# Cross-attention and quantised feed-forward: guard products contract 64 rounded rows on alternating halves of TensorE's array, with all orders redone

**Profile.** How to read it: one execution, slowest core, us unless ns; L and a number is a source line. 1 busy time by engine, 2 the same in 40 slices (tenths; PEclk the granted TensorE clock), 3 DMA queues, 4 the chain that set the end, 5 groups by cost and what they waited for, 6 DMA issues and landing times.

```text
span 96.5 us, 1739 instructions; the slowest of 8 cores (95.0 to 96.5 us)
## 1 busy us (share of the span) xinstructions
PE 93.5 (97%) x563; PEld 60.0 (62%) x563; DVE 76.8 (80%) x221; ACT 57.9 (60%) x122; POOL 52.9 (55%) x72
## 2 busy tenths in 40 slices
PE   4969999999999999999999999999799999999998
PEld 1313466546776588875778876568697455566563
DVE  1268898999999689957698799999989889954940
ACT  0544186898768848648937537354839697265500
POOL 7888308299500498998007783889598300039200
DMA  2999981000005899000000000000000000000023
GB/s 25 270 225 236 236 370 54 0 0 0 10 0 180 246 262 388 10 14 0 0 0 0 0 0 0 0 7 0 0 0 3 0 7 0 0 0 0 0 109 109
DMA packets 2810, 6.66 MB, mean 69 GB/s; under 512 B 498, under 2 KB 1138, under 8 KB 2418
## 3 DMA queue, kind: packets, MB, share of 16 engines
q1 hardware_dynamic: 2226, 5.78, 19.8%
q10 hardware_dynamic: 576, 0.79, 3.3%
HBM read 6.04 MB, written 0.52 MB: 68 GB/s over the span
## 4 chain that ended last, share of the span: by engine, by line
PE 78%; DVE 14%; DMA 4%; issue 2%; ACT 1%
PE U L1264 14%; PE G L1127 11%; PE U L1157 10%; PE A L1072 8%; PE G L1264 5%; DMA c_rows<-c 4%; PE B L1110 3%; PE B L1113 3%; PE B L1111 3%; DVE V L784 3%; PE B L1114 3%; PE A L1236 2%; PE G L1139 2%; PE A L1157 2%; DVE nmq L752 2%
## 5 line engine op out<-in xcount | busy, mean ns | idle before, releaser
L1127 PE MATMUL G<-Ek,cT 128*65 128x512 f32 x32 | 16.3, 592 | 0.0
L1264 PE MATMUL U<-warm 128*128 128x512 bf16 x63 | 16.0, 379 | 0.0
L1157 PE MATMUL U<-Mblk,Eq 128*128 128x130 f32 x112 | 15.3, 279 | 0.5 <-DVE V L784 0.5
L1157 PEld LDWEIGHTS U<-Mblk,Eq 128*128 128x128 f32 x112 | 14.0, 190 | 1.7 <-issue 0.9
L750 DVE TENSOR_REDUCE nmk<-A 128x1 bf16<-128x512 f32 x16 | 10.9, 684 | 2.3 <-PE A L1072 2.3
L482 ACT ACTIVATE Eq<-B 128x512 f32<-128x512 f32 x16 | 9.2, 596 | 5.6 <-PE B L1114 5.3
L482 ACT ACTIVATE Ek<-B 128x512 f32<-128x512 f32 x16 | 9.2, 593 | 4.7 <-PE B L1111 4.7
L1264 PE MATMUL G<-warm 128*128 128x512 bf16 x24 | 9.9, 549 | 1.3 <-DVE magic L898 1.3
L752 DVE TENSOR_REDUCE nmq<-A 128x8 bf16<-128x512 f32 x16 | 10.6, 676 | 0.3 <-PE A L1072 0.2
L1072 PE MATMUL A<-cS,wkS 128*128 128x512 f32 x16 | 10.1, 652 | 0.8 <-DVE cS L718 0.8
L1264 PEld LDWEIGHTS U<-warm 128*128 128x128 bf16 x63 | 6.1, 98 | 6.3 <-issue 1.1
(11 more groups left out here) (175 smaller groups left out, 202.2 us busy)
## 6 DMA issues: line engine op xcount, KB each, us to landing
fw_raw<-w SPq DMA_DIRECT2D x1, 1024.0 KB, 8.3
c_rows<-w SPq DMA_DIRECT2D x1, 1024.0 KB, 7.8
ffn_rows<-rowsB SPq DMA_DIRECT2D x1, 1024.0 KB, 10.5
c_rows<-c SPq DMA_DIRECT2D x4, 128.0 KB, 6.6
x_rows<-x SPq DMA_DIRECT2D x4, 128.0 KB, 6.8
xr<-xg SPq DMA_DIRECT2D x2, 256.0 KB, 8.2
cT<-ctxT SPq DMA_DIRECT2D x1, 390.0 KB, 7.2
wk_raw<-wk ACTq DMA_DIRECT2D x1, 256.0 KB, 3.0
```

What stands on the lines that cost most here:

```text
L1127: last = pe.matmul(G[0:KK, :], cT[:, b, j, :], Ek[b % 2][:, j, :], start=j == 0, stop=j == NJ - 1)
L1157: last = pe.matmul(bank[:, q * UW:q * UW + MW], Eq[b][:, q, j * P:(j + 1) * P], Mblk[b % 2][:, q, :], start=True, stop=True)
L1264: pe.matmul(bank[:, 0:512], warm[:, 0:P], warm[:, :], start=True, stop=True)
```

**Old kernel.**

| | before |
|---|---|
| median of 3 runs | 98.08 us (98.02 to 98.5) |
| span of the profiled execution, slowest core | 96.5 us |
| device time of the profiled execution | not recorded; only its span is |
| spans of the 8 cores | 95.0 to 96.5 us |
| granted TensorE clock | 1.000 on every core |
| busy: TensorE, VectorE, ScalarE, GpSimd | 97%, 80%, 60%, 55% |
| keep_warm products in the profiled core | 87 |

**Task.**

```python
# x, ctx: (32, 64, 512): 64 channels (c) by 512 positions (n); 8 heads of 64
q = layernorm(x, axis=-1)
qh = einsum('bcn,oc->bon', q, Wq).reshape(b, 8, 64, 512)
kh = einsum('bcn,oc->bon', ctx, Wk).reshape(b, 8, 64, 512)
vh = einsum('bcn,oc->bon', ctx, Wv).reshape(b, 8, 64, 512)
qh = softmax(qh, axis=-2) * SCALE         # over the 64 channels of a head
kh = softmax(kh, axis=-1)                 # over the 512 positions
context = einsum('bhdn,bhen->bhde', kh, vh)
out = einsum('bhde,bhdn->bhen', context, qh)
out = einsum('bcn,oc->bon', out.reshape(b, 512, 512), Wo) + bo
x = x + out / norm(out, axis=1) * g * sqrt(64)
# then x + FFN(layernorm(x)): two int8-fake-quantised 512x512 linears with a GELU between
```

**Change tried.** The guard products contract only the 64 rounded rows. Even guards use rounded copies on partitions 0 to 63 (`cA`, `qA`), odd guards those on partitions 64 to 127 (`cS`, `qS`, whose rounded and low halves have traded places). Guards wait for the rounded copies alone. The lists of all engines are reordered, with guards in pairs one directly behind the other; the number of keep_warm products goes from 87 to 50: 10, 2, 4, 5 and 3 in the start, 26 in the tail. The extracts below leave most of the reordered lists out.

```diff
@@ c_lo
-                pool.wait_ge(c_hi[b], 1)
-                pool.tensor_tensor(cS[b][C:P, :], cin[b][0:C, :], cS[b][0:C, :].bitcast(F32), ALU.subtract).then_inc(pool_done, 1)
+                pool.wait_ge(c_again_a[b], 1)
+                pool.tensor_tensor(cS[b][0:C, :], cin[b][0:C, :], cA[b][0:C, :].bitcast(F32), ALU.subtract).then_inc(pool_done, 1)
@@ prep_c
-                act.activation(cS[b][0:C, :], cin[b][0:C, :], ACT.Copy).then_inc(c_hi[b], 1)
+                act.activation(cS[b][C:P, :], cin[b][0:C, :], ACT.Copy).then_inc(c_hi[b], 1)
@@ guard
-                if n == 0:
-                    pe.wait_ge(c_lo0_v if b == 0 else pool_done, 1 if b == 0 else pool_at(f"c_lo{b}"))
+                half = slice(n % 2 * C, (n % 2 + 1) * C)
+                if n < 2:
                     pe.wait_ge(wk_hi_a, 1)
-                if n == 4:
-                    pe.wait_ge(q_lo0_v if b == 0 else pool_done, 1 if b == 0 else pool_at(f"q_lo{b}"))
+                    pe.wait_ge((c_again_a, c_hi)[n][b], 1)
+                elif n in (4, 5):
                     pe.wait_ge(wq_hi_a, 1)
-                lhsT, rhs = (wkS[:, cols], cS[b][:, :]) if n < 4 else (qS[b][:, cols], wqS[:, :])
+                    pe.wait_ge((q_again_a, q_hi)[n - 4][b], 1)
+                c, q = ((cA, qA), (cS, qS))[n % 2]
+                lhsT, rhs = (wkS[half, cols], c[b][half, :]) if n < 4 else (q[b][half, cols], wqS[half, :])
                 pe.matmul(guard_bank(i), lhsT, rhs, start=True, stop=True).then_inc(guard_t, 1)
@@ TensorE's list, start
             guard(0, 0)
+            guard(0, 1)
             keep_warm("start", 2)
-            guard(0, 1)
+            guard(0, 2)
+            guard(0, 3)
             keep_warm("start", 4)
-            guard(0, 2)
-            keep_warm("start", 3)
-            guard(0, 3)
-            keep_warm("start", 1)
+            k_row(0)
+            keep_warm("start", 5)
             a_products()
-            keep_warm("start", 1)
-            k_row(0)
-            keep_warm("start", 3)
-            keep_warm("head", 3)
             logits(0, 0)
@@ VectorE's list, start
+            wk_lo0()
             c_lo0()
+            maximum(0, 0)
+            maximum(0, 1)
             input_stats(0)
+            maximum(0, 2)
             input_moments(0)
-            rsqrt("p0", "w")
-            maximum(0, 0)
-            rsqrt("p0", "seed")
-            maximum(0, 1)
-            rsqrt("p0", "s", "q1", "q2", "r")
-            maximum(0, 2)
-            rsqrt("p0", "y")
+            maximum(0, 3)
+            rsqrt("p0", "w", "seed", "s", "q1", "q2", "r", "y")
             input_shift("p0")
-            maximum(0, 3)
-            wk_lo0()
```

More of the change, by code:

```diff
@@ L554, in _ @@
             act.dma_start(wo_raw[:, :, :], woT).then_inc(wo_in, 16)
+            wk_hi()
+            c_again(0)
             prep_c(0)
[L556 to L561, removed]
+            c_again(1)
             k_row(0)
             wq_hi()
+            q_again(0)
+            prep_q(0)
             exp(0, 0)
             exp(0, 1)
+            prep_c(1)
+            prep_c(2)
+            c_again(2)
+            a_copy(0)
             exp(0, 2)
-            c_again(2)
-            q_again(0)
-            prep_c(2)
+            a_copy(1)
+            q_again(1)
+            exp(0, 3)
+            q_rows(0)
             prep_q(1)
[L571 to L574, removed]
             kv_copy(0)
@@ L577, in _ @@
             exp(0, 5)
+            c_again(3)
             exp(0, 6)
+            exp(0, 7)
+            prep_c(3)
             k_row(1)
-            exp(0, 7)
             exp(1, 0)
-            c_again(3)
             exp(1, 1)
+            q_rows(1)
             exp(1, 2)
-            q_again(1)
             exp(1, 3)
-            q_rows(1)
+            q_again(2)
+            exp(1, 4)
             prep_q(2)
-            q_again(2)
+            exp(1, 5)
             kv_copy(1)
-            scales_copy(0)
-            exp(1, 4)
-            exp(1, 5)
             k_row(2)
+            q_again(3)
             exp(1, 6)
-            prep_q(3)
             exp(1, 7)
@@ L600, in _ @@
             exp(2, 2)
-            q_rows(2)
-            q_again(3)
+            prep_q(3)
             exp(2, 3)
             square(0)
-            weight_copy(0, 0)
-            exp(2, 4)
             inverses_copy(0)
             kv_copy(2)
+            q_rows(2)
+            exp(2, 4)
             exp(2, 5)
-            k_row(3)
+            scales_copy(0)
             exp(2, 6)
             exp(2, 7)
+            k_row(3)
+            square(1)
             exp(3, 0)
             exp(3, 1)
-            square(1)
             exp(3, 2)
             exp(3, 3)
+            variance(0)
+            kv_copy(3)
             q_rows(3)
-            kv_copy(3)
-            variance(0)
             exp(3, 4)
@@ L624, in _ @@
             exp(3, 7)
-            weight_copy(0, 1)
-            weight_copy(1, 0)
+            gelu_table()
+            diagonal(0, 0)
+            weight_copy(0, 0)
             first_round(0)
             square(2)
-            diagonal(0, 0)
+            weight_copy(0, 1)
             square_last()
@@ L632, in _ @@
             transposed(0, 0, 1)
-            weight_copy(1, 1)
-            gelu_table()
+            weight_copy(1, 0)
             first_gelu()
             variance(1)
-            scales_copy(1)
+            weight_copy(1, 1)
             first_round(1)
+            inverses_copy(1)
             diagonal(1, 0)
-            inverses_copy(1)
             transposed(1, 0, 0)
+            transposed(0, 1, 0)
+            transposed(0, 1, 1)
             diagonal(0, 1)
-            transposed(0, 1, 0)
             gelu_half(0)
             gelu_half(1)
-            transposed(0, 1, 1)
             diagonal(1, 1)
+            scales_copy(1)
             transposed(1, 1, 0)
@@ L716, in c_lo0 @@
             def c_lo0():
[L717 to L718 removed]
+                dve.wait_ge(c_again_a[0], 1)
+                dve.tensor_tensor(cS[0][0:C, :], cin[0][0:C, :], cA[0][0:C, :].bitcast(F32), ALU.subtract).then_inc(c_lo0_v, 1)
             def q_n0():
@@ L912, in _ @@
-            wk_lo0()
-            q_n0()
-            q_lo0()
[L915 to L920, removed]
+            maximum(0, 3)
+            rsqrt("p0", "w", "seed", "s", "q1", "q2", "r", "y")
+            input_shift("p0")
+            input_stats(1)
+            input_stats(2)
+            input_moments(1)
+            rsqrt("p1", "w")
+            input_moments(2)
@@ L921, in _ @@
+            rsqrt("p1", "seed")
+            q_n0()
+            rsqrt("p1", "s", "q1", "q2", "r")
+            maximum(0, 4)
+            maximum(0, 5)
+            rsqrt("p1", "y")
+            input_shift("p1")
+            q_lo0()
             maximum(0, 6)
-            rsqrt("p1", "r", "y")
             maximum(0, 7)
-            input_shift("p1")
+            weight_max(0, 0)
+            q_sel()
             maximum(1, 0)
-            q_sel()
             maximum(1, 1)
-            input_stats(2)
@@ L929, in _ @@
             maximum(1, 2)
+            input_stats(3)
             maximum(1, 3)
-            input_moments(2)
+            m_sums(0)
+            m_normalise(0, 0)
+            m_normalise(0, 1)
             maximum(1, 4)
             maximum(1, 5)
-            input_stats(3)
-            m_sums(0)
+            head_sums(0, 0)
             input_moments(3)
[L937 to L941, removed]
+            divide(0, 0)
@@ L942, in _ @@
             weight_max(0, 1)
-            rsqrt("p2", "sq")
+            rsqrt("p2", "w", "seed")
             maximum(1, 6)
-            head_sums(0, 0)
             maximum(1, 7)
[L947 to L952, removed]
+            rsqrt("p2", "sq", "s")
             maximum(2, 0)
-            weight_scale(0)
-            identity_copy("ident16", ident16)
+            rsqrt("p2", "q1", "q2", "r")
@@ L956, in _ @@
             head_sums(0, 1)
+            rsqrt("p2", "y")
             input_shift("p2")
+            divide(0, 1)
             maximum(2, 1)
-            divide(0, 1)
             maximum(2, 2)
-            weight_max(1, 0)
             maximum(2, 3)
             head_sums(0, 2)
+            divide(0, 2)
+            weight_max(0, 2)
+            weight_max(0, 3)
+            weight_scale(0)
             weight_inverse(0)
-            divide(0, 2)
+            weight_max(1, 0)
+            weight_max(1, 1)
@@ L966, in _ @@
+            head_sums(0, 3)
+            divide(0, 3)
             m_sums(1)
@@ L968, in _ @@
             m_normalise(1, 1)
+            head_sums(1, 0)
+            divide(1, 0)
             maximum(2, 4)
             maximum(2, 5)
-            head_sums(0, 3)
-            divide(0, 3)
             maximum(2, 6)
-            head_sums(1, 0)
             maximum(2, 7)
-            divide(1, 0)
-            weight_max(1, 1)
+            head_sums(1, 1)
+            divide(1, 1)
             weight_max(1, 2)
```

(188 more changed lines are left out.)

35 lines of the change are left out of this document (15 added, 20 removed), and 11 rows, old and new, of the table POOL_STEPS.

**Forecast.** TensorE's issue time was taken to pace the kernel from about 14 us to the last attend product, VectorE close behind, then a VectorE and ScalarE tail. Of 5.2 us gains, 4 were counted: 98.1 - 4 = 94.1 us, range 91.8 to 97.2.

**Outcome.** The kernel now needs 3.4% more time.

| | before | changed |
|---|---|---|
| device time, median of 4 runs | 98.29 us | 101.82 us |
| ratio, 95% interval | | 1.034 (1.027 to 1.040) |
| profiled execution: device time, span of its slowest core | span 96.5 us | 102.24 us, span 100.5 us |
| granted TensorE clock, cores of the profiled execution | 1.00 on all | 1.00, 1.00, 0.983, 0.982, 0.981, 0.996, 1.00, 0.997 |
| median span of cores with a clock of 0.995 or more | 95.9 us | 98.9 us |

The change makes the kernel 3.4% slower. Cores with a mean clock of 0.995 or more lost about 3.0 us; the others took 0.9 us more (median 99.8 us). The row of median spans is taken over all executions; its "before" comes from the runs beside the experiments. A few executions ran in a slower state, among them three of the four of experiment 1; the ratios leave them out.

The account below looks back on a forecast made before the run.

Parts of the forecast that it names:

- two guards on the two halves of the array take one slot of 0.23 us: Packed stretch up to the last attend product: 28 of 32 guards pair into 14 slots, removing 3.2 us.
- The first logits can begin near 12: Start: the four maxima can end near 10.5 us, so the first logits product can begin near 12.
- Some 2 us earlier: Start: gain claimed for the first logits product, counted from its beginning at 14.16 us before the change.
- has some 7 us of slack: VectorE from 10 to 73 us: some 7 us of slack, although busy 4.89 of 5 us in one stretch.
- keeps its chain: Tail, some 23 us behind the last attend: chain unchanged, fewer warm-up products cost or give little.
- strongest other way: Halves don't run at once, VectorE sets the pace, tail clock drops, about 3 us longer: 99.5 us; slower had 0.07.
- no gain by the halves: Condition of the strongest other way: halves don't run at once, each guard pair still takes 0.46 us.

Follow-up runs that it names:

- experiment 1: The kernel before, with only its guard products changed to contract 64 rows on array halves, orders and waits kept: 104.56 us in one execution, 107.9 to 109.7 in the other three.

**Why the prediction was wrong.**

It said 94.1 us, 91.8 to 97.2, and gave 0.87 to faster; the time was 101.8 us, 3.4% above before. The stretch from the first logits product to the last attend product, where the gain was to come from, went from 59.1 to 63.2 us; the start before it became 0.7 us shorter, the tail behind it 0.3 us longer (medians of eight cores).

**The step that failed first: two guards on the two halves of the array take one slot of 0.23 us, so 14 such pairs give 3.2 us.** The guards do run at once, but a pair between whole-array products costs 0.62 us, against 0.46 for two whole-array guards back to back: in the traces the weights of a half are not loaded while the whole array streams, nor the other way round, and each change costs 0.20 us. In a series of products put at the end of the kernel both halves together did give two products per 0.23 us, and 128 and 64 rows in turn 0.43 us each. What was taken for -3.2 us of TensorE is 14 x 0.16 = +2.2 us, of which some 0.7 us arrived: with guards that contract 65 or 72 rows of the whole array and all else kept, cores with a steady clock took 98.25 us instead of 98.9. In the old orders, where TensorE sets the pace, the half-array product alone put the kernel at 104.6 us. The Trainium skill, "TensorE: Matmul & The Clock Gate", Part 3, says that products in distinct row groups run concurrently; the trace agrees, at most 0.01 us between their starts in 11 of 14 pairs. It says too that a weight load overlaps products in flight only when the row group differs. Here loads for the same rows overlap freely (products 0.23 us apart with loads of 0.18 us), and it is the change of height that doesn't; the measurement decides.

**The start.** "The first logits can begin near 12" was right: 12.3 us on the median core. "Some 2 us earlier" was not. The first logits product at 14.16 us, from which it was counted, belongs to the one core of the kernel before that ran TensorE at half rate up to about 10 us, with the clock column at 1.00; the median core was at 13.0, and the gain is 0.7 us. The first batch then lost it again: from its first logits product to its eighth logits tile the changed kernel took 11.8 us, before 10.7, along a chain of VectorE's steps.

**VectorE "has some 7 us of slack" between 10 and 73 us, and the tail "keeps its chain".** This is the step that carried the rest, and it failed by more than a size. Counting slack took VectorE's durations as fixed, and in new orders they aren't. The new orders set two of its operations behind GpSimd's on the path: a multiplication and sum over 512 columns (z) took 1.78 us instead of 0.74, two roundings in the tail 2.11 instead of 0.61. VectorE's share of the chain went from 14% to 38%. With GpSimd made to wait at the two places and all else kept, the kernel took 100.2 us instead of 101.8, and the cores that keep their clock 97.05 instead of 98.9. That the tail was nearly as long as before (23.7 us for 23.4) is luck: the slowed roundings added 1.1 us, and without them it would have been 0.8 us shorter. The Trainium skill, "SBUF — State Buffer", section "Who interferes with whom", says that a VectorE instruction with two SBUF inputs, or in a mode that uses both ports, and a GpSimd instruction that reads SBUF exclude each other for their whole length, the first going first. The trace agrees: z began 0.04 us behind a GpSimd sum of 1.27 us and took 1.03 us longer than its 0.75, and with the order turned round it took 0.75; in the kernel before, where z went first, it was the sum that took 1.65 us.

**The clock.** The prediction's strongest other way had it fall from thinned warm-up products and cost 3 us in the tail, for 99.5 us. Of the eight profiled cores one fell in the tail, after TensorE had stood 1.03 us behind the second rounding, and its tail took 25.2 us instead of 23.7: 1.5 us. Two more had the low clock in the start, between 5 and 15 us, and that has nothing to do with the rounding. Kernels in the new orders that kept the slow rounding had such a fall in the tail on 9 of 40 profiled cores, those in which GpSimd waited for it on none of 24, with the same number of warm-up products; with that one wait the device time fell by 1.4 us. So the side was named, one of its two conditions (no gain by the halves) as well; VectorE's two stalls were in no branch. Whether more warm-up products would have held the clock, in the tail or in the start, was not tried.

**The main cause of the measured outcome.** Of the 3.0 us that cores with a steady clock lost, 98.9 against 95.9, the two collisions between GpSimd and VectorE that the new orders created are 1.85 us (98.9 to 97.05), the placing on halves 0.7 us (97.05 to 96.35), and 0.45 us is left with ordinary guards and neither collision: with both undone the kernel was at 99.2 us, still 1.1% (0.4 to 1.7) behind before. That rest is small only as a sum. In the same kernel the stretch from the first logits product to the last attend product is 61.5 us, 2.5 us longer than before, and the start is 0.9 and the tail 0.7 us shorter (medians of the profiled cores, which put the rest at 0.9 us and not 0.45, since the kernel before was 0.5 us shorter in its profiled execution than in the others). The 2.5 us belong to the new orders and the clearing of eight rows. They were not split by experiment; the trace shows in them 0.75 us of TensorE's wait ahead of the third attend block of the last batch, and in the first batch a third stall of the same kind, a VectorE step of 0.93 us instead of 0.15 that ends together with a GpSimd subtraction, which no run took away. So the orders brought nothing in the stretch that they were made for, and lost most by what they put side by side on two other engines.

**What to carry to other kernels.**

Array halves pay when many products of that height follow one another; a single pair between whole-array products pays for two changes of the array, which here was more than the second product. So time the new product between its real neighbours before reordering anything for it. When orders change, list for both traces every VectorE operation that takes longer than its usual time, and the GpSimd operation that was running: slack counted from busy time doesn't contain these stalls, and one wait on the engine that isn't on the path can take them away.

**What the runs showed of the hardware that was not expected.**

- A change between the whole array and a half of it costs 0.20 us with rounded float weights (products 0.43 us apart instead of 0.23) and about 0.1 us in bfloat16 (0.32 instead of 0.22), in both directions. A 65-row product costs nothing of this kind: 0.23 us among 128-row ones.
- Products on different halves overtake each other: in the series of products put at the kernel's end a product of the next line started at 100.61 us, ahead of one of the line before at 100.84.
- TensorE can be slow in the start without the clock column showing it. With half-array guards and both collisions taken away, one core's second group of two warm-up products took 1.04 us and five more 2.34 us, up to 13.6 us, where another core had them at 0.61 and 1.24 us; both rows say 1.00, and the first core's span was 98.9 us against 97.0. The kernel before has such a core too, the slowest, whose page is read first. So compare a start over all cores, and not on the slowest one. What makes a core start so is open.
- Cheaper guards alone made the device time no better (102.2 for 101.8 us) although each core with a steady clock gained 0.65 us, since 14 of 32 cores met the lower clock instead of 7. The slowest core decides, so a faster median core can be worth nothing.
